# A graph-attention kernel: rounded parts made by GpSimd from an SBUF copy, and side units spread over the ticks of a group

## The chip, the cores and the metric

The kernel runs on one core of a Trainium2 chip. The metric is device time in microseconds. A core has a TensorE (PE, with its weight loads shown as PEld), a VectorE (DVE), a ScalarE (ACT), a GpSimd (POOL) and a SyncE (SP), each with an instruction stream of its own, worked off in order; semaphores order them against each other. Of the engines that compute, TensorE, VectorE and ScalarE work on PSUM here, GpSimd only on SBUF.

## The reference

For each of 8 graphs with 1024 nodes of 512 features, one attention layer of 16 heads of 32 features is computed on relu(layernorm(x)), with the adjacency as an additive bias, and added to x:

```python
h = jnp.maximum(_layernorm(x, axis=-1), 0.0)
q, k, v = (split_heads(h @ W.T) for W in (Wq, Wk, Wv))
a = jnp.einsum('bhnd,bhmd->bhnm', q, k) * D ** -0.5 + (adj + adj)[:, None]
row_nonzero = jnp.any(a != 0, axis=-1, keepdims=True)
a = jnp.where(row_nonzero, a, -jnp.inf)
p = jax.nn.softmax(a, axis=-1)
p = jnp.where(jnp.isnan(p), 0.0, p)
o = jnp.einsum('bhnm,bhmd->bhnd', p, v).transpose(0, 2, 1, 3).reshape(B, N, D)
return x + o @ Wo.T
```

All is float32. The adjacency input is 8 x 1024 x 1024.

## The kernel before

A graph (b) has four groups (g) of four heads (j), a group has eight tiles (t) of 128 query rows. The program of each engine is written out over **ticks**: eight ticks to a tile, so 64 to a group and 256 to a graph. The first and last graph are written out by themselves, graphs 1 to 6 are the body of a loop.

In every even tick TensorE makes the scores of one head and tile (128 x 1024, two products, line 529, written to one of two places in PSUM). VectorE adds the bias and finds the row maximum (line 810), ScalarE takes the exponential (line 650) into SBUF. Ten ticks behind (T_LAG), every tick transposes one 128-wide column block of a tile's four heads (four transposes into `blockT`, line 494, two places), and ScalarE (five blocks of eight, line 619) or VectorE (blocks 1, 3 and 7, line 819) brings it to SBUF into one of eleven rooms of `probsT`. In each tick whose number is 3 modulo 8, TensorE multiplies eight such blocks by v (64 small products, line 504). I call two ticks that begin with an even one a **pair**, and eight from a multiple of 8 a **block of ticks**.

Beside this run the **side units**. All use one place in PSUM, `side`, one after the other; the next may begin only when the one before is out of it (`side_retired`). A unit of kind k, q or vT is a projection in four parts of three products each (line 464), v and hT are one part of four transposes, o (the output projection) four parts of two float32 products (line 480), rT and rB bring the row sums to the layout of the outputs (lines 472 and 475). `plan()` says in which tick of its group each part stands on TensorE: four parts of a projection in four ticks that follow each other, in group 0 two in a tick. The unit is retired in the tick of its last part, at the end of that tick's work, on ScalarE and VectorE.

Products of float32 are made exact enough by splitting a factor into a rounded part (`hi`, fp32r) and the rest (`lo`). For units k, q and hT ScalarE reads `side` and writes the rounded part (lines 575, 597, 608), then VectorE reads `side` again and subtracts it (lines 701, 706), and only then is `side` free. SyncE waits for it, and stacks k and q: sixteen transfers of 64 KB for a unit, from `part_hi` and `part_lo` to `k_stack` or `q_stack` (lines 321 and 331), one group of four for each head j. The scores of a new group begin with q of unit ("q", 0), which is computed in the group before; k is double buffered, q is not. GpSimd only computes 1/sqrt(var + eps) for the layer norm (lines 871 and 874, one column each), in the order of the tiles.

Of the kernel before, what the change touches and what calls it, by code (L numbers as in the profile page):

```python
# [10 lines left out]
P = 128  # L11
# [18 lines left out]
ROOMS = 11  # L30
# [3 lines left out]

def plan():
    def four(s):
        return s, s + 1, s + 2, s + 3

    def two(s):
        return s, s, s + 1, s + 1  # L40

    parts = []
    for g in range(G):
        if g == 0:
            where = {("q", 1): two(1), ("rT", 1): (11,), ("rB", 1): (13,), ("k", 0): two(15), ("vT", 0): two(21),
                     ("v", 0): (24,), ("k", 1): two(29), ("vT", 1): two(35), ("v", 1): (38,), ("q", 0): two(43),
                     ("rT", 0): (47,), ("rB", 0): (49,)}
            for t in range(T):
                where["o", t] = two((4, 6, 8, 18, 26, 32, 40, 52)[t])
        elif g == G - 1:  # L50
            where = {("q", 1): two(1), ("k", 0): four(15), ("k", 1): four(31), ("rT", 1): (37,), ("rB", 1): (39,),
                     ("vT", 0): two(41), ("v", 0): (44,), ("q", 0): four(46), ("vT", 1): four(53), ("v", 1): (58,),
                     ("rT", 0): (59,), ("rB", 0): (61,)}
            for t in range(T):
                where["hT", t] = ((4, 6, 8, 10, 22, 24, 26, 28)[t],)
        else:
# [3 lines left out]
        for unit, slots in sorted(where.items(), key=lambda kv: kv[1][0]):  # L60
            for p, s in enumerate(slots):
                parts.append((g * SLOTS + s, g, unit, p, p == len(slots) - 1))
    return parts
# [15 lines left out]
def ranks(first, last):  # L79
# [8 lines left out]
SPLIT = ("hT", "k", "q")  # L88
SPLITS = [gu for gu in RANK[False, False] if gu[1][0] in SPLIT]

# [14 lines left out]
    tuple((G - 1) * SLOTS + 13 + 2 * (t - 4) + n for n in (0, 1, 4)) for t in range(4, T)]  # L105
# [10 lines left out]
def adj_gnn(nc, x, adj, wq, wk, wv, wo, ident_in, pick_in, out):  # L116
    with ExitStack() as ctx:
# [23 lines left out]
        part_lo = sb("part_lo", [P, D], F32R)  # L141
        k_stack = sb("k_stack", [P, 2, J, N], F32R)
# [57 lines left out]
        side_retired = sem("side_retired")  # L200
        k_stacked = [[sem(f"k_stacked{c}{j}") for j in range(J)] for c in range(2)]
# [49 lines left out]

        def w_slot(g, n):

            return (g * 3 + W_ORDER.index(n) - 3) % 2
# [39 lines left out]


        @block.sync
        def _(sp):
# [17 lines left out]
            def stack_k(buf, c, index, parts=part):  # L315

                hi, lo = parts
                wait_apart(sp, side_retired, index + 1)
# [5 lines left out]
            def stack_q(c, index, used, parts=part):  # L324

                hi, lo = parts
                wait_apart(sp, side_retired, index + 1)
# [31 lines left out]
            stack_k(0, 0, HEAD.index(("k", 0)))  # L359
            stack_k(0, 1, HEAD.index(("k", 1)), first_part["k", 1])  # L360
            wait(sp, side_computed, HEAD.index(("q", 1)) + 1)
            wait(sp, w_kept["q"], 32)
            stack_q(0, HEAD.index(("q", 0)), 0, first_part["q", 0])
# [4 lines left out]
            stack_q(1, HEAD.index(("q", 1)), 0)  # L368
# [9 lines left out]
            def body(b, first, last):  # L378
                for tick in range(BSLOTS):
                    g, group_tick = tick // SLOTS, tick % SLOTS  # L380

                    for gu, u in units_ending(tick - 1, first, last):
# [10 lines left out]
                        if u[0] == "k":  # L393
                            stack_k((gu + 1) % 2, u[1], index)
                        if u[0] == "q":

                            stack_q(u[1], index, b * STEPS + gu * T * J + (T * J // 2 if u[1] == 0 else 0))
# [39 lines left out]
        def _(pe):  # L437
            def side_part(b, g, unit, p, end, index, head=False, bank=side[:, :], behind=0):
# [10 lines left out]
                elif kind in ("k", "q", "vT"):  # L449
# [119 lines left out]
        def _(act):  # L569
            def retire(b, g, unit, index, hi=part[0], head=False, bank=side[:, :]):  # L570

                kind, c = unit
                if kind == "hT":
                    act.wait_ge(side_computed, index + 1)
# [3 lines left out]
                elif kind == "vT":  # L578

                    act.wait_ge(side_computed, index + 1)  # L580
                    nc.scalar.activation(v_sb[:, g % 2, c * 4:(c + 1) * 4, :],
                                         bank[:, :].rearrange("p (i n) -> p i n", i=4), ACT.Copy
                                         ).then_inc(side_retired, 1)
                elif kind == "v":
                    act.wait_ge(side_computed, index + 1)
                    nc.scalar.activation(v_sb[:, g % 2, c * 4:(c + 1) * 4, :],
                                         bank[:, :].rearrange("p (i n) -> p i n", i=4), ACT.Copy
                                         ).then_inc(side_retired, 1)
                elif kind == "k":
                    act.wait_ge(side_computed, index + 1)  # L590
                    if head:
                        wait(act, w_lo_set, c)
                    elif c == 0:
                        stacked(q_stacked[1], b * G + g)
                    else:
                        stacked(k_stacked[0], b * G + g + 1)
# [13 lines left out]
            def stacked(parts, count):  # L610

                for j in range(J):
                    wait(act, parts[j], count * 16 * 4)
# [286 lines left out]
```

## Time and profile before

| | |
|---|---|
| median of 3 runs | 3057.93 us (3057.47 to 3060.61) |
| the profiled execution's own time | 3053.76 us |
| its span, first to last instruction | 3051.9 us |
| mean granted TensorE clock | 0.992 |
| TensorE busy | 2887.2 us (95%) |
| ScalarE busy | 2085.9 us (68%) |
| VectorE busy | 2072.9 us (68%) |
| GpSimd busy | 51.5 us (2%) |
| mean busy share of the 16 DMA engines | 32.6% (the queue that SyncE feeds) |

The page of the profile gives busy time for each engine; ends of matmuls are modelled, and one that is held up in the middle of a merged row makes the row longer. The time from the start of one pair's scores to the start of the next (line 529) is free of that, and the cost of parts is read from it below. One group of the middle of the loop takes 85 to 113 us in this measure, and the graphs of the loop repeat each other closely.

### The profile page before, as it was taken

To read this page: it belongs to the slowest core of one execution; us is meant where nothing else is said; L and a number is where in the kernel's file an instruction comes from. 1 tells how busy PE (TensorE), PEld (TensorE's weight loads), DVE (VectorE), ACT (ScalarE), POOL (GpSimd) and SP (SyncE) were. 2 spreads that over 40 slices of the span, in tenths; PEclk is the share of its full clock that TensorE was granted. 3 is DMA by queue.
4 is the path that set the end of the run, shared out by engine and by line. 5 is a ranking of instruction groups with operands and counts; after the bars stand their busy time and mean duration, and the time that the engine had idled before them with its cause. 6 is when DMAs were issued, how large, how long until landed. Compare 5 with 4: busy or idle time off the path is not lost.

```text
span 3051.9 us, 83148 instructions
## 1 busy us (share of the span) xinstructions
PE 2887.2 (95%) x30272; PEld 2272.9 (74%) x30272; DVE 2072.9 (68%) x3781; ACT 2085.9 (68%) x3716; POOL 51.5 (2%) x132
## 2 busy tenths in 40 slices
PE   6999999999999999999899998999989999999998
PEld 4777777777677776777777777777776777777775
DVE  5667766777567775677756777567775677756774
ACT  4677756777567774777747776577765777657774
POOL 0000000000000000000000000000000000000000
PEclk8999999999999999999999999999999999999999
DMA  7333333224322243223432234322343233432221
GB/s 243 116 80 77 113 115 86 75 71 123 106 81 72 74 134 93 82 67 78 139 88 81 67 88 126 95 74 70 92 119 98 71 77 91 128 89 70 67 54 43
DMA packets 235489, 283.29 MB, mean 93 GB/s; under 512 B 38544, under 2 KB 133904, under 8 KB 234288
## 3 DMA queue, kind: packets, MB, share of 16 engines
q1 hardware_dynamic: 235056, 277.63, 32.6%
q8 instruction: 257, 4.21, 0.6%
q14 instruction: 176, 1.44, 0.2%
HBM read 120.19 MB, written 23.07 MB: 47 GB/s over the span
## 4 chain that ended last, share of the span: by engine, by line
PE 81%; issue 8%; ACT 5%; DVE 4%; SPq 1%; DMA 1%; ACTq 0%; DVEq 0%; POOL 0%; POOLq 0%
PE blockT L494 23%; PE side L464 17%; PE o_acc L504 16%; PE scores L529 15%; PE side L480 7%; ACT probs L650 3%; DVE probsT L819 2%; PE side L475 1%; PE scores L480 1%; ACT probsT L619 1%; SPq L331 1%; DVE hT_lo L706 1%; ACT part_hi L597 1%; ACT hT_hi L575 1%; ACT part_hi L608 0%
## 5 line engine op out<-in xcount | busy, mean ns | idle before, releaser
L810 DVE CUSTOM_DVE_ANT_0 scores<-scores,adj_sb 128x1024 f32<-128x1024 f32 x1024 | 1257.7, 1228 | 671.6 <-PE scores L529 666.4
L650 ACT ACTIVATE probs<-scores,neg_max 128x1024 f32<-128x1024 f32 x1024 | 1145.6, 1119 | 194.4 <-DVE neg_max L810 151.7
L494 PE MATMUL blockT<-ident,probs 128*128 128x128 f32 x8192 | 1177.7, 275 | 52.3 <-DVE probsT L819 47.5
L494 PEld LDWEIGHTS blockT<-ident,probs 128*128 128x128 f32 x8192 | 967.9, 141 | 319.2 <-DVE probsT L819 78.6
L619 ACT ACTIVATE probsT<-blockT 128x512 f32<-128x512 f32 x1280 | 757.3, 600 | 611.7 <-PE blockT L494 587.2
L529 PE MATMUL scores<-k_stack,q_stack 128*128 128x512 f32 x2048 | 736.6, 441 | 61.1 <-issue 26.8
L464 PE MATMUL side<-hT_hi,w_part 128*128 128x512 f32 x1488 | 622.9, 432 | 3.4 <-DMA w_part<-wv_split 3.4
L819 DVE COPY probsT<-blockT 128x512 f32<-128x512 f32 x768 | 525.8, 685 | 107.8 <-PE blockT L494 99.0
L504 PE MATMUL o_acc<-probsT,v_sb 128*32 128x128 f32 x16384 | 500.3, 274 | 0.0
L504 PEld LDWEIGHTS o_acc<-probsT,v_sb 128*32 128x32 f32 x16384 | 431.6, 110 | 62.3 <-issue 60.3
L529 PEld LDWEIGHTS scores<-k_stack,q_stack 128*128 128x128 f32 x2048 | 330.4, 190 | 197.7 <-issue 97.6
L464 PEld LDWEIGHTS side<-hT_hi,w_part 128*128 128x128 f32 x1488 | 283.3, 190 | 41.8 <-issue 3.6
L464 PE MATMUL side<-hT_lo,w_part 128*128 128x512 f32 x744 | 293.3, 394 | 0.0
L480 PE MATMUL side<-wo_sb,oT 128*128 128x512 f32 x448 | 214.1, 600 | 2.4 <-DVE part_lo L701 1.8
L650 ACT ACTIVATION_READ_ACCUMULATOR probs<-scores,neg_max 128x1 f32 x1024 | 207.1, 202 | 0.0
L464 PEld LDWEIGHTS side<-hT_lo,w_part 128*128 128x128 f32 x744 | 143.6, 193 | 5.7
L810 DVE DVE_READ_ACCUMULATOR2_ANT neg_max<- 128x1 f32 x1024 | 144.6, 141 | 0.0
L701 DVE SCALAR_TENSOR_TENSOR part_lo<-side,part_hi 128x512 fp32r<-128x512 f32 x124 | 85.5, 690 | 76.9 <-ACT part_hi L608 44.3
L480 PEld LDWEIGHTS side<-wo_sb,oT 128*128 128x128 f32 x448 | 76.2, 190 | 62.0 <-issue 53.6
L721 DVE TENSOR_TENSOR xbuf<-side,xbuf 128x512 f32<-128x512 f32 x56 | 38.8, 692 | 64.4 <-PE side L480 64.4
L625 ACT ACTIVATE oT<-o_acc 128x512 f32<-128x512 f32 x64 | 38.3, 599 | 33.3 <-PE o_acc L504 32.8
L871 POOL TENSOR_SCALAR var_eps<-moments 128x1 f32<-128x1 f32 x64 | 14.7, 230 | 2540.8 <-DVE moments L680 2540.7
(62 smaller groups left out, 838.2 us busy)
## 6 DMA issues: line engine op xcount, KB each, us to landing
xbuf<-in_x SPq DMA_DIRECT2D x128, 256.0 KB, 3.2
adj_sb<-in_adj SPq DMA_DIRECT2D x64, 512.0 KB, 4.2
k_stack<-part_hi SPq DMA_DIRECT2D x504, 64.0 KB, 2.0
k_stack<-part_lo SPq DMA_DIRECT2D x504, 64.0 KB, 2.0
q_stack<-part_hi SPq DMA_DIRECT2D x504, 64.0 KB, 2.0
q_stack<-part_lo SPq DMA_DIRECT2D x504, 64.0 KB, 2.0
out<-xbuf SPq DMA_DIRECT2D x64, 256.0 KB, 2.1
w_part<-wk_split SPq DMA_DIRECT2D x31, 512.0 KB, 4.4
```

The lines of the kernel that those rows point to most:

```text
L464: last = nc.tensor.matmul(bank[:, :], weights[w], h[:, p, c * D:(c + 1) * D], start=p == 0 and i == 0, stop=p == KC - 1 and i == 2)
L480: last = nc.tensor.matmul(bank[:, :], oT[:, p, c * P:(c + 1) * P], wo_sb[:, p, :], start=p == 0, stop=p == KC - 1)
L494: last = nc.tensor.transpose(blockT[:, mi % 2, j * P:(j + 1) * P], probs[:, t % 2, j, mi * P:(mi + 1) * P], ident[:, :])
L504: last = nc.tensor.matmul(o_acc[j * HD:(j + 1) * HD, (t % 4) * P:(t % 4 + 1) * P], v_sb[:, gi % 2, mi, j * HD:(j + 1) * HD], probsT[:, roo ...
L529: mm = nc.tensor.matmul(scores[:, s % 2, c * D:(c + 1) * D], q_stack[:, j, t * P:(t + 1) * P], k_stack[:, g % 2, j, c * D:(c + 1) * D], st ...
L619: nc.scalar.activation(probsT[:, room(i), :], blockT[:, mi % 2, :], ACT.Copy).then_inc(act_brought, 1)
L625: nc.scalar.activation(oT[:, half_index // 2 % G, half_index % 2 * D:(half_index % 2 + 1) * D], o_acc[:, :], ACT.Copy).then_inc(o_brought, 1)
L650: nc.scalar.activation(probs[:, t % 2, j, :], scores[:, s % 2, :], ACT.Exp, bias=neg_max[:, g % 2, t * J + j:t * J + j + 1], scale=-1.0, a ...
L701: nc.vector.scalar_tensor_tensor(parts[1], bank[:, :], 1.0 if kind == "k" else SCALE / 2, parts[0].bitcast(F32), ALU.mult, ALU.subtract).t ...
L721: nc.vector.tensor_tensor(xbuf[:, c % 4, :], bank[:, :], xbuf[:, c % 4, :], ALU.add).then_inc(side_retired, 1)
L810: nc.vector.tensor_tensor_reduce(out=scores[:, s % 2, :], in0=scores[:, s % 2, :], in1=adj_sb[:, t, :], scale=-2.0, scalar=BIG, op0=ALU.ad ...
L819: nc.vector.tensor_copy(probsT[:, room(i), :], blockT[:, m % 2, :]).then_inc(dve_brought, 1)
```

## The change

For k, q and hT of the steady program ScalarE now copies `side` once to a new SBUF tile `raw` (with the ReLU or the scale), which frees `side`. GpSimd makes the rounded part from `raw`, and then subtracts it from `raw`, in the order of the units. ScalarE waits before the next such copy until GpSimd is done with `raw` (`raw_parted`), SyncE stacks when `raw_parted` is reached, and TensorE waits for it before k of a graph's first group. The waits for the stacking of earlier parts move from ScalarE to GpSimd. VectorE loses these subtractions. The units of the head keep ScalarE and VectorE.

`plan()` is written anew: an order of the units for each group, and for each tick modulo 8 how many parts it may take. In groups 1 and 2 that is one in ticks 0, 1, 4, 6 and 7 and none in 2, 3 and 5. A unit starts two ticks behind the end of the one before it (after an o one tick), and not before a given tick. `probsT` has ten rooms in place of eleven. The layer norm of tiles 4 to 7 moves to other ticks of group 3, and GpSimd's program follows the ticks, as the others do. Retirements stay at the end of the tick of the last part.

The diff, cut to its core:

```diff
-ROOMS = 11
+ROOMS = 10
+RETIRE_AT = {"ACT": {0: (0, 1), 1: (0, 1)}, "DVE": {0: (0, 1), 1: (0, 1)}}
+SMALL = ("v", "rT", "rB", "hT")
+GAP = (1, 2, 2, 2)
 def plan():
-            where = {("q", 1): four(1), ("rT", 1): (9,), ("rB", 1): (13,), ("k", 0): four(15), ("vT", 0): four(21),
-                     ("v", 0): (26,), ("k", 1): four(29), ("vT", 1): four(35), ("v", 1): (40,), ("q", 0): four(43),
-                     ("rT", 0): (49,), ("rB", 0): (51,)}
...
+    orders[1] = [(("q", 1), 0), (("rT", 1), 9), (("rB", 1), 13), (("k", 0), 0), (("vT", 0), 0), (("v", 0), 0),
+                 (("k", 1), 0), (("vT", 1), 0), (("v", 1), 0), (("q", 0), 41), (("rT", 0), 52), (("rB", 0), 55)]
+    orders[2] = orders[1]
...
+    at_tick = {0: (0, 1, 0, 0, 0, 2, 1, 1), 1: (1, 1, 0, 0, 1, 0, 1, 1), 2: (1, 1, 0, 0, 1, 0, 1, 1),
+               3: (1, 1, 1, 0, 1, 1, 1, 1)}
+    at_tick[0] = (2, 2, 1, 0, 2, 2, 2, 2)
...
+        tick, left = 0, at_tick[g][0]
+        for unit, soonest in orders[g]:
+            count = 1 if unit[0] in SMALL else 4
+            if tick < soonest:
+                tick, left = soonest, at_tick[g][soonest % 8]
+            for p in range(count):
+                while left == 0:
+                    tick += 1
+                    left = at_tick[g][tick % 8]
+                parts.append((g * SLOTS + tick, g, unit, p, p == count - 1))
+                left -= 1
+            tick += GAP[g] if unit[0] == "o" else 2
+            left = at_tick[g][tick % 8]
...
-    tuple((G - 1) * SLOTS + 13 + 2 * (t - 4) + n for n in (0, 1, 4)) for t in range(4, T)]
+    tuple((G - 1) * SLOTS + (15, 19, 23, 29)[t - 4] + n for n in (0, 1, 3)) for t in range(4, T)]
...
+        raw = sb("raw", [P, D])
...
+                        if p == 0 and n == "k" and g == 0:
+                            wait(pe, raw_parted, part_index(b - 1, G - 1, ("hT", 4 * c + 3)) + 1)
...
+            def retire(b, gu, unit, index):
+                kind, c = unit
+                act.wait_ge(side_computed, index + 1)
+                if kind in SPLIT:
+                    wait(act, raw_parted, part_index(b, gu, unit))
+                if kind == "hT":
+                    nc.scalar.activation(raw[:, :], side[:, :], ACT.Relu).then_inc(side_retired, 1)
+                elif kind == "k":
+                    nc.scalar.activation(raw[:, :], side[:, :], ACT.Copy).then_inc(side_retired, 1)
+                elif kind == "q":
+                    nc.scalar.activation(raw[:, :], side[:, :], ACT.Copy, scale=SCALE / 2).then_inc(side_retired, 1)
...
+            def split(b, g, unit, index):
+                kind, c = unit
+                n = part_index(b, g, unit)
+                wait_apart(pool, side_retired, index + 1)
...
+                nc.gpsimd.tensor_copy(hi, whole).then_inc(raw_rounded, 1)
+                wait_apart(pool, raw_rounded, n + 1)
+                nc.gpsimd.tensor_tensor(lo, whole, hi.bitcast(F32), ALU.subtract).then_inc(raw_parted, 1)
```

TensorE's program at the end of group 1 of a loop graph, ticks 56 to 59 of 64, before (scores are line 529, transposes 494, products with v 504; register instructions are left out):

```order
L529 MATMUL scores<-k_stack,q_stack 128x512 x2
...
L494 MATMUL blockT<-ident,probs 128x128 x4
...
L494 MATMUL blockT<-ident,probs 128x128 x4
...
L529 MATMUL scores<-k_stack,q_stack 128x512 x2
...
L494 MATMUL blockT<-ident,probs 128x128 x4
...
L494 MATMUL blockT<-ident,probs 128x128 x4
L504 MATMUL o_acc<-probsT,v_sb 32x128 x32
```

The same ticks after the change (scores are now line 561, transposes 526, the products of a side part 496, products with v 536):

```order
L561 MATMUL scores<-k_stack,q_stack 128x512 x2
...
L526 MATMUL blockT<-ident,probs 128x128 x4
L496 MATMUL side<-hT_hi,w_part 128x512
L496 MATMUL side<-hT_lo,w_part 128x512
L496 MATMUL side<-hT_hi,w_part 128x512
...
L526 MATMUL blockT<-ident,probs 128x128 x4
L496 MATMUL side<-hT_hi,w_part 128x512
L496 MATMUL side<-hT_lo,w_part 128x512
L496 MATMUL side<-hT_hi,w_part 128x512
...
L561 MATMUL scores<-k_stack,q_stack 128x512 x2
...
L526 MATMUL blockT<-ident,probs 128x128 x4
L536 MATMUL o_acc<-probsT,v_sb 32x128 x32
```

The last two parts of ("q", 0) stand there now, in ticks 56 and 57, where no side part stood; before they stood in ticks 45 and 46.

VectorE's program around the end of ("q", 0) in group 1 before, with what each row waits for (line 810 is the maximum, 701 the subtraction, 819 brings a block of `probsT`):

```order
L810 ISA scores,neg_max<-scores,adj_sb 128x1024 [waits qk_done]
L810 ISA neg_max 128x1
...
L750 SCALAR_TENSOR_TENSOR keep<-row_sum,keep 128x16 [waits r_step]
...
L701 SCALAR_TENSOR_TENSOR part_lo<-side,part_hi 128x512 [waits hi_split]
...
L819 COPY probsT<-blockT 128x512 [waits pv_done]
```

The subtraction stands between two pieces of the main work. After the change it is on GpSimd, whose program around the change from group 2 to group 3 reads as follows (("q", 0), then ("q", 1), then the first hT):

```order
L931 CAST part_hi<-raw 128x512 [waits side_retired,k_stacked10,k_stacked11,k_stacked12,k_stacked13]
...
L933 TENSOR_TENSOR part_lo<-raw,part_hi 128x512 [waits raw_rounded]
...
L931 CAST part_hi<-raw 128x512 [waits side_retired,q_stacked00,q_stacked01,q_stacked02,q_stacked03]
...
L933 TENSOR_TENSOR part_lo<-raw,part_hi 128x512 [waits raw_rounded]
...
L931 CAST hT_hi<-raw 128x4x128 [waits side_retired]
...
L933 TENSOR_TENSOR hT_lo<-raw,hT_hi 128x4x128 [waits raw_rounded]
```

Each unit is a rounding copy and a subtraction that waits for it; hT no longer has a row on VectorE.

## Rows read from the trace of the kernel before

**Rows 1.** The page, busy time, share of the span and instructions.
```profile
PE 2887.2 (95%) x30272; PEld 2272.9 (74%) x30272; DVE 2072.9 (68%) x3781; ACT 2085.9 (68%) x3716; POOL 51.5 (2%) x132
```

**Rows 2.** Windows: groups 1, 3, 0, then 24 ticks without side parts.
```profile
1260.31:1345.12 84.81, 81.47 (x922) 66.40 (x922) 59.82 (x109) 63.81 (x115) 0.00 (x0) 1.00 0.31 82
1429.98:1525.25 95.27, 85.39 (x955) 70.48 (x955) 69.36 (x130) 69.89 (x126) 3.17 (x8) 1.00 0.45 129
1147.12:1260.31 113.19, 111.36 (x987) 80.92 (x987) 65.33 (x115) 62.24 (x111) 0.00 (x0) 0.98 0.29 81
2949.87:2976.54 26.67, 24.66 (x316) 19.13 (x312) 20.58 (x39) 22.06 (x40) 0.00 (x0) 1.00 0.16 48
```

**Rows 3.** Timeline of TensorE: start, duration, engine, line, what [idle before <-releaser].
```profile
1256.81 0.73 PE L529 MATMUL scores<-k_stack,q_stack 128*128 128x512 f32 x2
...
1258.16 0.71 PE L529 MATMUL scores<-k_stack,q_stack 128*128 128x512 f32 x2
...
1271.07 0.66 PE L494 MATMUL blockT<-ident,probs 128*128 128x128 f32 x4 [0.67 <-DVE probsT L819]
...
1290.15 0.64 PE L529 MATMUL scores<-k_stack,q_stack 128*128 128x512 f32 x2
...
1292.88 0.64 PE L529 MATMUL scores<-k_stack,q_stack 128*128 128x512 f32 x2
...
1294.84 0.71 PE L529 MATMUL scores<-k_stack,q_stack 128*128 128x512 f32 x2
...
1339.74 1.96 PE L504 MATMUL o_acc<-probsT,v_sb 128*32 128x128 f32 x64
1341.62 0.73 PE L529 MATMUL scores<-k_stack,q_stack 128*128 128x512 f32 x2
```

**Rows 4.** Timeline of TensorE: two o parts, a rB part, the loop's end.
```profile
1184.29 1.98 PE L480 MATMUL side<-wo_sb,oT 128*128 128x512 f32 x4
1186.11 0.60 PE L494 MATMUL blockT<-ident,probs 128*128 128x128 f32 x4
...
1517.67 0.66 PE L475 MATMUL side<-rT,pick 32*128 32x128 f32 x4
...
1525.25 1.22 PE L529 MATMUL scores<-k_stack,q_stack 128*128 128x512 f32 x2 [5.39 <-issue]
```

**Rows 5.** Lines: VectorE's subtractions and one over 2048 columns; mean ns.
```profile
L701 DVE SCALAR_TENSOR_TENSOR part_lo<-side,part_hi 128x512 fp32r<-128x512 f32 x124 | 85.5, 690 | 76.9 <-ACT part_hi L608 44.3 <-ACT part_hi L597 32.6
...
L706 DVE SCALAR_TENSOR_TENSOR hT_lo<-side,hT_hi 128x512 fp32r<-128x512 f32 x56 | 38.6, 689 | 10.0 <-ACT hT_hi L575 10.0
...
L763 DVE TENSOR_TENSOR k_stack<-probs,k_stack 128x2048 fp32r<-128x2048 f32 x2 | 4.6, 2292 | 1.5 <-ACT k_stack L632 1.5
```

**Rows 6.** Timeline around ("q", 0) of group 1, and issue to landing.
```profile
1324.55 0.63 PE L529 MATMUL scores<-k_stack,q_stack 128*128 128x512 f32 x2
...
1325.92 0.40 PE L464 MATMUL side<-hT_hi,w_part 128*128 128x512 f32 x1
...
1326.35 0.60 ACT L608 ACTIVATE part_hi<-side 128x512 fp32r<-128x512 f32 x1
...
1326.98 0.69 DVE L701 SCALAR_TENSOR_TENSOR part_lo<-side,part_hi 128x512 fp32r<-128x512 f32 x1 [0.29 <-ACT part_hi L608]
...
1327.36 1.11 ACT L650 ACTIVATE probs<-scores,neg_max 128x1024 f32<-128x1024 f32 x1
...
1327.90 1.15 SPq L331 DMA_DIRECT2D q_stack<-part_hi  x2
...
q_stack<-part_hi SPq DMA_DIRECT2D x504, 64.0 KB, 2.0
```

**Rows 7.** Timeline: GpSimd beside VectorE.
```profile
338.43 0.54 DVE L692 TENSOR_SCALAR xbuf<-xbuf,moments,rstd 128x512 f32<-128x512 f32 x1
338.45 0.57 POOL L874 TENSOR_TENSOR rstd<-var_eps,half 128x1 f32<-128x1 f32 x1
...
338.89 1.23 DVE L810 CUSTOM_DVE_ANT_0 scores<-scores,adj_sb 128x1024 f32<-128x1024 f32 x1
```

More of the change, by code:

```diff
@@ L63, in plan @@
+        assert tick <= SLOTS + 1, (g, tick)
     return parts
@@ L293, in units_ending, with units_due @@
             return [(g, u) for s, g, u, _, end in PLAN if s == tick and end and exists(g, u, first, last)]
+        def units_due(tick, place, first, last, engine):
+            return [gu for late in (1, 0) for gu in units_ending(tick - late, first, last)
+                    if (gu[1][0] in BY_ACT) == (engine == "ACT")
+                    and RETIRE_AT[engine][(tick - late) % 2] == (late, place)]
         @block.sync
@@ L313, in load_w, with stack_k @@
                              ).then_inc(w_loaded[slot], 16)
-            def stack_k(buf, c, index, parts=part):
+            def stack_k(buf, c, done, count, parts=part):
                 hi, lo = parts
-                wait_apart(sp, side_retired, index + 1)
+                wait_apart(sp, done, count)
                 for j in range(J):
@@ L569, in _, with retire_head @@
         def _(act):
-            def retire(b, g, unit, index, hi=part[0], head=False, bank=side[:, :]):
-                kind, c = unit
+            def retire_head(n):
+                (kind, c), bank = HEAD[n], head_bank(n)
+                hi = first_part.get(HEAD[n], part)[0]
+                act.wait_ge(side_computed, n + 1)
                 if kind == "hT":
-                    act.wait_ge(side_computed, index + 1)
                     nc.scalar.activation(hT_hi[:, :, c * P:(c + 1) * P],
@@ L636, in _, with sides @@
                     split_w(SPLIT_AT[n])
-                retire(0, 0, unit, n, first_part.get(unit, part)[0], head=True, bank=head_bank(n))
+                retire_head(n)
+            def sides(b, tick, place, first, last):
+                for gu, u in units_due(tick, place, first, last, "ACT"):
+                    retire(b, gu, u, unit_index(b, first, last, gu, u))
             def body(b, first, last):
@@ L641, in body @@
                     g, t, mi = tick // SLOTS, tick % SLOTS // 8, tick % 8
+                    sides(b, tick, 0, first, last)
                     i = tick - T_LAG
@@ L660, in body @@
                         bring_o(hh, (b * BSLOTS) + i + 1, o_used)
-                    for gu, u in units_ending(tick, first, last):
-                        bb, gg = fed(b, gu, u) if u[0] in ("k", "q", "vT", "v") else (b, gu)
-                        retire(bb, gg, u, unit_index(b, first, last, gu, u))
+                    sides(b, tick, 1, first, last)
             bodies(act, body, lambda: None)
@@ L813, in body @@
                             accum_out=neg_max[:, g % 2, t * J + j:t * J + j + 1]).then_inc(max_done, 1)
+                    sides(b, tick, 0, first, last)
                     i = tick - T_LAG
@@ new lines, in _, with body @@
+            for t in range(T):
+                find_rstd(0, t)
+            def body(b, first, last):
+                for tick in range(BSLOTS):
+                    if not last:
+                        for t, slots in enumerate(NORM_AT):
+                            if slots[1] == tick:
+                                find_rstd(b + 1, t)
+                    for gu, u in units_ending(tick, first, last):
+                        if u[0] in SPLIT:
+                            split(b, gu, u, unit_index(b, first, last, gu, u))
```

142 lines of the change are left out of this document (68 added, 74 removed).

## The prediction, made before the changed kernel ran

> **What bounds the kernel now.** I read the page first. TensorE is busy 95% of the span, VectorE and ScalarE 68% each, GpSimd 2% [rows 1]. So work taken from VectorE is worth nothing by itself. The question is what TensorE spends beyond its own work. Its busy share can't tell, since a merged row grows when it is held up inside. So next I took the timeline of TensorE and measured from the scores of one pair of ticks to the scores of the next. A pair without a side part takes 1258.16 - 1256.81 = 1.35 us, one with a projection part 1294.84 - 1292.88 = 1.96, one with two 1292.88 - 1290.15 = 2.73. The 64 products with v add 1341.62 - 1339.74 = 1.88 [rows 3]. A part thus costs 0.61 to 0.77, about 0.69. Two o parts in one tick cost 1186.11 - 1184.29 = 1.82, so 0.91 each, and rB about 0.6 [rows 4]. A v or hT part is four transposes, of which an empty pair holds eight in the larger half of its 1.35 us: 0.4 each, and rT half of that (my estimates).
>
> A block of eight ticks without side parts therefore holds 4 x 1.35 + 1.88 = 7.3 us of TensorE's work. The third view, windows, shows that such blocks really take 26.67 / 3 = 8.89 us [rows 2]. There ScalarE and VectorE, which alternate with TensorE through two places for scores and two for transposes, set the pace, and 1.6 us of TensorE are lost. Group 1 has 24 projection parts (16.6 us), two v (0.8) and two rT with rB (1.6): 8 x 7.28 + 19 = 77.2 us. It takes 84.81 [rows 2], so 7.6 are lost. Two sorts of loss are seen. The last two blocks of the group hold only rT and rB between them, and so run at the softmax's pace, while others hold five or six parts. And where a unit ends, VectorE first waits for ScalarE's rounded part and then subtracts, with TensorE's next `blockT` behind it: one wait of 0.67 [rows 3] stands just so in the first block. The subtractions' wait for ScalarE is 76.9 us in the kernel, beside 85.5 + 38.6 us of work [rows 5]. Group 3 takes 95.27 and group 0 113.19 [rows 2].
>
> **The change, part by part.**
>
> *The spread.* In groups 1 and 2 each block now gets up to four parts, at ticks 0, 1, 4, 6 and 7 of it, none beside the products in tick 3. By the same pair costs (+0.61 for one part, +1.38 for two) the eight blocks are: four of 7.28 + 1.38 + 2 x 0.61 = 9.88; two with v and three parts, 9.67; the last with two parts of q, rT and rB, 9.46; and the second, with rT and rB alone, 8.1, which I lift to the floor of 8.89. That is 77.2. I leave 0.3 a block for waits in pairs that are still shorter than the softmax's turn (1.96 against 8.89 / 4 = 2.2): 79.6, against 84.8, so -5.2. The bounds of this leftover are nothing and the 0.9 a block of today (7.6 / 8).
>
> Group 3, in the same way: 10.3, 8.9 (floor), 10.5, 10.8, 8.9 (floor), 11.3, 10.4 and 9.5, together 80.6. To that come the loop's end, 5.4 us that no plan touches [rows 4], the leftover of 2.4, and 0.5 for blocks with three hT, where ScalarE has 22.06 / 3 + 3 x 0.6 = 9.2 us of work: 88.9.
>
> Group 0 has 32 o parts (29.1): 58.2 + 16.6 + 2.4 + 29.1 = 106.3 of work. The granted clock of 0.98 there [rows 2], half speed for some microseconds behind the idle loop end, is 2.2 more, and I leave 1.6: 110.1, against 113.2. Little is won, as TensorE is full there already.
>
> *GpSimd's pair of operations.* The trace has no 512-column operation on GpSimd. From below: a two-input operation on one column takes 0.57 [rows 7], two of them 1.1 us. From above: VectorE's subtraction of 2048 columns, 2.29 [rows 5], twice: 4.6. Between them: VectorE's slope is (2292 - 690) / 1536 = 1.04 ns a column, 0.53 for 512, so 0.57 + 0.53 = 1.1 each and 2.2 a pair. I take 2.2, nearest to the row of GpSimd itself. Some 180 pairs are 400 us of an engine that was idle, and each is hidden behind TensorE unless something waits. The Trainium skill (GPSIMD Engine Reference, Performance versus the Vector engine) advises against such work on GpSimd: 4497 ns for 2048 float32 columns of a two-input add, 2293 on VectorE. This trace agrees on VectorE, with 2292 [rows 5]; by the page a subtraction of 512 is an estimated 1.1 us, and the sum would stay as it is.
>
> *Who waits for a pair.* The k parts have many ticks; only two places are close. First, ("q", 0) in groups 1 and 2 moves from ticks 43 to 46 to 54 to 57, and the next group's scores need it. Before, TensorE's last product ended at 1325.92 + 0.40 = 1326.32, ScalarE and VectorE were done at 1327.67, the first transfer went out at 1327.90, and they follow at some 0.62 (two are 1.15 long, and there is a gap) [rows 6]: the four for head 0 are landed at 1327.9 + 3 x 0.62 + 2.0 = 1331.8, 5.5 us behind the unit's end. Now VectorE's 0.69 becomes 2.2 plus a semaphore's 0.1. And the unit ends in an odd tick, in which ScalarE first takes the exponential of scores begun in that pair: 1327.36 + 1.11 is 3.9 behind such scores at 1324.55 [rows 6], while two parts end 2.7 behind them, 1.2 later. So 5.5 - 0.7 + 2.3 + 1.2 = 8.3 us are needed. From tick 58 to the next group stand 1.35 + 1.88, 1.35 + 0.2 and 1.35 + 0.6 = 6.7, and some 0.5 of waits: it is 1 us late. Head 1's four transfers come 2.5 later, its scores 2.7 later, so there is no second wait. That is +1.0 at the start of groups 2 and 3; in group 0 q ends at tick 47, and behind group 3 the loop's 5.4 cover it. SyncE has 16 transfers (10 us) behind that wait, and what follows, ("q", 1), starts six ticks on.
>
> Second, hT units two ticks apart: ScalarE's next copy waits until GpSimd has done with `raw`. 0.6 + 2.2 and two hops are 3.0, against the 2 ticks of 2 to 3 us plus ScalarE's own queue; it about fits, and is in the leftover. GpSimd's waits for stacking leave ScalarE, and cost nothing at either place: the transfers are 10 us and the units 13 or more ticks apart. Layer-norm steps queue behind a pair on GpSimd, and VectorE would wait for them; they are spaced two ticks from their use, also about even. The tenth room costs nothing either: the block that needs it comes behind the products that free it in TensorE's own order.
>
> *VectorE's relief.* 124 us of work and 87 of waits (76.9 + 10.0) [rows 5] leave its queue. This is what lets me take the leftover at 0.3 and not at 0.9; it isn't counted twice.
>
> **The sum.** Group 0 -3.1, group 1 -5.2, group 2 -4.2, group 3: 88.9 + 1.0 = 89.9, -5.4; a graph of the loop -17.9, six of them -107. Graph 0 has no o and gains only in its groups 1 to 3, -15. Graph 7 makes nothing for a following graph in group 3: -12. Together -134 from 3053.8, the profiled execution's own time: 2920. The median of the runs is 4 us above that execution, 0.14%, which I don't add.
>
> **The rivals.**
>
> *A slow pair (A).* If a pair costs 4.6 us, q is 2.4 us later at 14 starts of a group, 34 us, and ScalarE is held before four close copies in each of seven graphs, by about 4.6 + 0.8 - 3 - 1 = 1.4 each, 39; layer norms add some 20. With the sum: 3013. For it speaks that no row shows GpSimd at this width; against it that its fixed cost is 0.57 [rows 7].
>
> *All of the loss goes (B).* Without leftover and late q: 2.4 x 3 + 1.6 + 2 = 11 a graph more, 75: 2845. VectorE's relief speaks for it, the floor of 8.89 with no side unit at all against it.
>
> *GpSimd holds up VectorE (C), the slower side.* If an operation of either engine on SBUF blocks the other's, each pair stops a maximum on VectorE for part of its 2.2 us, and with two places for scores TensorE has about 1 us of slack. So 180 pairs x 1.2 = 216, minus 134: +82, 3136. It decides from 134 / 180 = 0.74 us a pair on. Against it: with GpSimd at work from 338.45 to 339.02, VectorE's SBUF operation took 0.54 and its maximum 1.23 [rows 7], as always; but those were one-column operations. The Trainium skill (SBUF — State Buffer, Who interferes with whom) has a VectorE instruction with two SBUF inputs block against a GpSimd read, and one with at most one not. The maximum reads one from SBUF and one from PSUM; by this rule C doesn't come, and the overlap in the trace agrees.
>
> *The spread doesn't do what it says (D).* The waits of a full block move with the parts, 0.9 a block stays, and the late q eats the floor's gain: within 6 us of before. The pairs with two parts at 2.73 exactly, without waits [rows 3], speak against it.
>
> **How the numbers follow.** The forecast 0.60, B 0.13, A 0.14, D 0.04, C 0.09. The forecast's own range is 2885 to 2965: leftover 0 to 0.9 in half the blocks. The range for all, 2865 to 3015, takes in A and part of B, and leaves out C, D and the rest of B. A measurement of this kernel tells 0.2% (6 us) from no change. Faster: 0.60 + 0.13 + 0.14 = 0.87; the same: 0.04; slower: 0.09.
>
> **What would show it.** Groups 1 and 2 at 79 to 82 us from scores to scores, group 3 near 90, group 0 near 110. No block of a loop graph under 8.9. GpSimd busy near 450 us, with pairs of about 2.2. VectorE near 1950, its maximum still at 1.23. At the start of groups 2 and 3 TensorE's scores wait about 1 us for a transfer. The wait of 5.4 at the loop's end stays. Groups 1 and 2 at 84 or more, or a maximum longer than 1.3, would make the prediction wrong.

## The result, and the profile after

The changed kernel takes 3033.55 us (median of 4 runs, 3028.92 to 3034.72) against 3057.7 us before (4 runs). The ratio is 0.9918, with a 95% interval of 0.9901 to 0.9935: faster by 0.8%, or 24 us, where 134 were forecast. The range from 2865 to 3015 doesn't hold it.

The page after, busy time by engine:

```profile
PE 2879.9 (95%) x30272; PEld 2294.2 (76%) x30272; DVE 1990.9 (66%) x3601; ACT 2096.4 (69%) x3716; POOL 392.4 (13%) x492
```

Beside [rows 1], VectorE fell by 82 us, where 124 us of subtractions left it (more on that at rival C), and GpSimd rose by 341, which is its 180 pairs. TensorE's busy time hardly moved, and its share is 95% as before. That row can't tell where 24 us came from.

The windows over the same three stretches as in [rows 2]: groups 1, 3 and 0 of graph 3, in the columns length, busy time of PE, PEld, DVE, ACT and POOL, granted clock, share of DMA, GB/s:

```profile
1247.84:1329.91 82.07, 80.39 (x922) 66.76 (x923) 58.48 (x106) 65.23 (x117) 7.61 (x8) 1.00 0.29 76
1411.90:1509.90 98.00, 88.12 (x954) 72.87 (x955) 64.01 (x117) 69.05 (x124) 25.85 (x32) 0.95 0.41 119
1135.62:1247.84 112.22, 110.75 (x987) 80.65 (x987) 63.63 (x111) 63.16 (x111) 7.55 (x8) 0.98 0.33 92
```

Group 1 gained 2.7 us (84.8 to 82.1, forecast 79.6), and group 2 about as much (82.0, forecast 80.6). Group 0 gained one (110.1 forecast). Group 3 lost 2.7, where 5.4 should have been won (89.9 forecast). Its granted clock is 0.95 and not 1.00. Where group 3 lost them is seen in the waits of the whole run (engine, line, who was waited for: us in total, times, longest):

```profile
PE scores L561 <- DMA q_stack<-part_lo: 38.2, 23, 4.9
DVE stats L706 <- DMA xbuf<-in_x: 32.1, 8, 4.6
...
PE side L496 <- DVE oT L748: 20.2, 7, 3.4
...
ACT raw L633 <- POOL hT_lo L933: 11.2, 20, 0.8
ACT raw L633 <- POOL part_lo L933: 11.0, 13, 1.1
```

Before, VectorE waited for x once, at the program's start, and of the other four rows none was there:

```profile
DVE stats L675 <- DMA xbuf<-in_x: 3.1, 1, 3.1
```

The timeline of SyncE's queue, VectorE and TensorE in group 3 shows what the second and third rows are:

```profile
1425.76 1.15 SPq L360 DMA_DIRECT2D q_stack<-part_hi  x2
...
1435.47 1.22 SPq L360 DMA_DIRECT2D q_stack<-part_lo  x2
...
1437.04 0.34 SPq L333 DMA_DIRECT2D xbuf<-in_x  x1
...
1439.68 0.69 DVE L706 BATCH_NORM_STATS2 stats<-xbuf 128x6 f32<-128x512 f32 x1 [3.73 <-DMA xbuf<-in_x]
...
1441.52 0.66 DVE L748 TENSOR_TENSOR oT<-side,oT 128x512 f32<-128x512 f32 x1
1441.68 1.11 ACT L683 ACTIVATE probs<-scores,neg_max 128x1024 f32<-128x1024 f32 x1 [2.47 <-DVE neg_max L841]
...
1442.42 0.50 PE L496 MATMUL side<-hT_hi,w_part 128*128 128x512 f32 x1 [2.48 <-DVE oT L748]
...
1444.52 2.77 PE L536 MATMUL o_acc<-probsT,v_sb 128*32 128x128 f32 x64
```

SyncE issues the sixteen transfers of ("q", 1) from 1425.76 to 1436.7. The load of x for tile 4 of the next graph stands behind them. VectorE reaches that tile's layer norm in tick 15 and stands 3.73 us. All that is behind it in VectorE's queue is late: the maximum, for which ScalarE's exponential waits 2.47 us, and `oT`, which has to empty `side` before TensorE's next part, for which TensorE stands 2.48 us. The products with v then take 2.77 us in place of 1.96 [rows 3]. Behind the wait the granted clock had fallen from its higher level (2.4 GHz) to its lower one (1.2): from 1443 to 1446 it is 0.50.

### The profile page after: what moved, and what is told of

The parts are those of the page before. It is cut to its first block, busy times and chain, and to the rows that moved or that the text cites. A ratio compares the mean times of both kernels' runs of the same rounds, so it can differ in the third digit from the quotient of the medians.

```text
span 3027.1 us, 84191 instructions
## 1 busy us (share of the span) xinstructions
PE 2879.9 (95%) x30272; PEld 2294.2 (76%) x30272; DVE 1990.9 (66%) x3601; ACT 2096.4 (69%) x3716; POOL 392.4 (13%) x492
## 4 chain that ended last, share of the span: by engine, by line
PE 80%; SPq 5%; issue 5%; DMA 3%; ACT 3%; POOL 2%; DVE 1%; ACTq 0%; POOLq 0%; DVEq 0%
PE blockT L526 24%; PE side L496 17%; PE scores L561 15%; PE o_acc L536 14%; PE side L512 6%; SPq L360 5%; DMA q_stack<-part_lo 2%; ACT probs L683 1%; POOL part_lo L933 1%; PE scores L512 1%; PE side L507 1%; DMA xbuf<-in_x 1%; POOL part_hi L931 1%; PE side L500 1%; ACT probsT L647 0%
## 5 line engine op out<-in xcount | busy, mean ns | idle before, releaser
L526 PE MATMUL blockT<-ident,probs 128*128 128x128 f32 x8192 | 1206.9, 275 | 9.0 <-DVE probsT L851 5.3
L526 PEld LDWEIGHTS blockT<-ident,probs 128*128 128x128 f32 x8192 | 989.9, 141 | 283.9 <-issue 50.3
L496 PE MATMUL side<-hT_hi,w_part 128*128 128x512 f32 x1488 | 635.9, 437 | 25.7 <-DVE oT L748 20.2
L931 POOL CAST part_hi<-raw 128x512 fp32r<-128x512 f32 x124 | 75.9, 612 | 2145.8 <-ACT raw L637 1247.1
L933 POOL TENSOR_TENSOR part_lo<-raw,part_hi 128x512 fp32r<-128x512 f32 x124 | 159.2, 1283 | 19.5 <-POOL part_hi L931 17.3
L639 ACT ACTIVATE v_sb<-side 128x512 f32<-128x512 f32 x124 | 74.4, 600 | 5.0 <-PE side L496 4.2
L933 POOL TENSOR_TENSOR hT_lo<-raw,hT_hi 128x512 fp32r<-128x512 f32 x56 | 71.9, 1284 | 9.3 <-POOL hT_hi L931 8.7
```

The source lines that it names most:

```text
L496: last = nc.tensor.matmul(bank[:, :], weights[w], h[:, p, c * D:(c + 1) * D], start=p == 0 and i == 0, stop=p == KC - 1 and i == 2)
L526: last = nc.tensor.transpose(blockT[:, mi % 2, j * P:(j + 1) * P], probs[:, t % 2, j, mi * P:(mi + 1) * P], ident[:, :])
L931: nc.gpsimd.tensor_copy(hi, whole).then_inc(raw_rounded, 1)
L933: nc.gpsimd.tensor_tensor(lo, whole, hi.bitcast(F32), ALU.subtract).then_inc(raw_parted, 1)
```

## The experiments

Each run is compared with the kernel before on the same chip; its median stood at 3056.4 to 3060.6 there. Times of groups are from scores to scores: for each block of ticks the median over the six graphs of the loop, and a group is the sum of its eight blocks.

**Which half of the change gives what.** The first run takes the plan alone, with ScalarE and VectorE as they were:

```diff
 # the kernel before, with
+ plan() and NORM_AT of the changed kernel
```

> The kernel before with the changed kernel's plan and layer-norm ticks alone; ScalarE and VectorE make the parts, eleven rooms. Theory (the spread brings the gain of groups 1 and 2, and the ticks of group 3 cost it back): groups 1 and 2 at 82 to 83 us, group 3 at 96 to 98, time 3025 to 3045 us. Rival (VectorE's relief brings it): groups 1 and 2 stay at 84 to 85 and group 3 goes to 98 or more, since a subtraction now stands in more blocks; 3060 to 3080 us.

Measured: 3015.71 us, ratio 0.9861 (0.9846 to 0.9876). Groups 1 and 2 are at 82.0 and 81.9, group 3 at 94.2, group 0 at 114.1. The time is below the span that either theory gave, by 9 us. The spread alone wins 42 us, more than the whole change. The theory's 96 to 98 for group 3 missed: the ticks cost it less when GpSimd isn't there. Now the other half, GpSimd's parts with the old plan:

```diff
 # the changed kernel, with
+ plan() and NORM_AT of the kernel before
```

> The changed kernel with the old plan and the old layer-norm ticks; GpSimd makes the parts from raw. Theory (spread): without it the two empty blocks of a group stay at the softmax's pace; groups 1 and 2 at 83.5 to 84.5, group 3 at 93 to 95, 3035 to 3055 us. Rival (VectorE's relief): groups 1 and 2 at 82 and the whole at 3030 or less.

Measured: 3032.7 us, ratio 0.9916 (0.9902 to 0.9929); groups 1 and 2 at 84.0, group 3 at 95.3. It is a little better than the theory's span. GpSimd's parts alone win 25 us. So the two halves win 42 and 25, and together 24: they get in each other's way. VectorE's wait for x is 10.2 us in the first, 11.2 in the second, and 32.1 with both. The plan puts the layer norm nearer to ("q", 1): in group 3 of graph 3 it comes due 16.2 us behind that unit's last product in the kernel before and 14.7 in the first run. GpSimd has the parts ready 3.3 us behind that product, where ScalarE and VectorE had them after 1.35, so the transfers start later.

**The late load.** Two runs take the wait away from two sides. The first moves the layer norm:

```diff
-    tuple((G - 1) * SLOTS + (15, 19, 23, 29)[t - 4] + n for n in (0, 1, 3)) for t in range(4, T)]
+    tuple((G - 1) * SLOTS + (19, 21, 25, 29)[t - 4] + n for n in (0, 1, 3)) for t in range(4, T)]
```

> The changed kernel, with the layer norm of tiles 4 to 7 beginning in ticks 19, 21, 25 and 29 of group 3 in place of 15, 19, 23 and 29. Theory (VectorE stands in tick 15 before the load of x for tile 4, which SyncE issues only behind the sixteen transfers of (q, 1)): VectorE's waits for x fall from 32 to under 3 us, group 3 from 97 to 91 to 92, half-speed stretches in it go, 2990 to 3000 us. Rival (group 3 is slow for its three hT units in a block, held by the one raw buffer): group 3 stays at 96 to 97, time as the changed kernel's.

Measured: 2999.04 us, ratio 0.981 (0.9796 to 0.9823). The waits for x are 3.1 us in all, which is the first load of the program; group 3 is at 93.1, its worst pair at 5.5 us in place of 8.8. The other leaves the layer norm where it is and moves the transfers:

```diff
+                        if u[0] == "q" and (u[1] == 0 or gu != G - 1 or last):
...
                             load_x(b + 1, u[1] + 4, False)
+                            if u[1] == 1:
+                                stack_q(1, raw_parted, part_index(b, G - 1, ("q", 1)) + 1,
+                                        b * STEPS + (G - 1) * T * J)
```

> The changed kernel, with the sixteen transfers of (q, 1) in group 3 issued by SyncE behind the loads of x for tiles 4 and 5 (tick 9 of the group) and not in tick 5; the layer norm stays in its ticks. Theory (the queue behind SyncE): the load for tile 4 goes out about 7 us sooner, VectorE doesn't wait in tick 15, group 3 at 91 to 93, 2990 to 3003 us; small waits may come where k waits for the stacking in tick 22. Rival (the load itself is slow, or hT is held by raw): group 3 at 96 to 97.

Measured: 2996.65 us, ratio 0.9794 (0.9781 to 0.9808), group 3 at 92.4. SyncE's order was the cause: the same transfers behind two loads, and 37 us come back, more than the change had won. (The medians of the changed kernel and of this run are 36.9 apart; each kernel's own runs spread over some 6 us, and the two profiled executions are 29 apart.) The rival had group 3 stay at 96 to 97. Group 3 remains 2.5 us above the forecast; the raw buffer, further down, is the rest of it.

**What GpSimd is worth with the loads in time.** The same move of the transfers in the kernel that has the plan alone:

```diff
 # the kernel of the first run (the plan alone), with
+                            if u[1] == 1:
+                                stack_q(1, unit_index(b, first, last, G - 1, ("q", 1)),
+                                        b * STEPS + (G - 1) * T * J)
```

> The spread alone (ScalarE and VectorE make the parts), with the transfers of (q, 1) in group 3 behind the loads of x, as in the run before. It tells what GpSimd's parts are worth once the loads are in time. Theory (GpSimd's relief of VectorE is worth about 1.3 us in groups 1 and 2, and the late q takes the same back; in group 0 it is worth 1.5, in group 3 nothing): 3000 to 3008 us, a little above 2997. Rival (the parts on GpSimd are worth much): 3015 or more.

Measured: 3011.03 us, ratio 0.9841 (0.9828 to 0.9855). That is 14 us above the run with GpSimd's parts (2996.65), some 3 more than the theory gave, so these parts do pay. In groups 1 and 2 they don't: 81.8 and 82.0 here, 82.1 and 82.0 there. The sixth block of ticks takes 11.3 us here and 10.4 with GpSimd, since no subtraction stands before `probsT` on VectorE, and the fourth 10.6 and 10.2; the last takes 9.7 here and 11.0 there. What VectorE's relief gives within a group, the late q takes at its end. The 14 us are won in group 0 (115.1 and 112.3): in the profiled executions its six in the loop are 13.5 us shorter.

**The late q.** ("q", 0) ends in tick 53 in place of 57:

```diff
-    at_tick = {... 1: (1, 1, 0, 0, 1, 0, 1, 1), 2: (1, 1, 0, 0, 1, 0, 1, 1), ...
+    at_tick = {... 1: (1, 1, 0, 0, 1, 1, 1, 1), 2: (1, 1, 0, 0, 1, 1, 1, 1), ...
-    (("k", 0), 0) ... (("k", 1), 0) ... (("q", 0), 41), (("rT", 0), 52), (("rB", 0), 55)
+    (("k", 0), 16) ... (("k", 1), 32) ... (("q", 0), 48), (("rT", 0), 57), (("rB", 0), 60)
```

> The changed kernel with the loads of x first, and in groups 1 and 2 a plan with parts also in ticks 5, 13, 21 and so on, so that (q, 0) ends in tick 53 and not 57; the last block of a group then holds rT and rB only. Theory (the late q costs 1.3 to 1.5 us at the start of groups 2 and 3): TensorE's waits for q_stack at these starts go, from 45 us to under 10, groups 1 and 2 at 81 to 81.5 (0.4 of it given back by the emptier block), 2980 to 2990 us. Rival (the softmax's pace takes the place of that wait): 82 again, 2995 to 3000.

Measured: 2984.4 us, ratio 0.9755 (0.9742 to 0.9769), groups 1 and 2 at 81.2 and 81.0. The waits:

```profile
PE scores L563 <- DMA q_stack<-part_lo: 44.7, 24, 5.7
```

in the run with the loads first, and

```profile
PE scores L563 <- DMA q_stack<-part_lo: 23.5, 6, 5.6
```

here. The expectation of under 10 was wrong: it had left out the loop's ends, where some wait has stood all along ([rows 4]) and a transfer is now among what it ends on. By the timelines of the scores, 7 of the 24 waits, 29.5 us, stood at the start of graphs 1 to 7, and the 6 that are left stand there too. The other 17, 15.2 us, stood in groups 2 and 3, and all are gone, with 12 us of time.

**The one raw buffer.** Two buffers in turn. For the space `probsT` has nine rooms:

```diff
-ROOMS = 10
+ROOMS = 9
-        raw = sb("raw", [P, D])
+        raw_two = sb("raw", [P, 2, D])
...
-                    wait(act, raw_parted, part_index(b, gu, unit))
+                    wait(act, raw_parted, part_index(b, gu, unit) - 1)
+                    raw = raw_of(gu, unit)
```

> The changed kernel with the loads of x first, and two raw buffers used in turn; for the space probsT has nine rooms and not ten. Theory (ScalarE is held by the one raw buffer where hT units are two ticks apart, and TensorE behind it): the second block of group 3 from 11.15 to about 9.5 us, the third from 12.2 to 11, group 3 from 92.4 to 89.5 to 90.5, 2975 to 2985 us. Rival (GpSimd's own rate holds them, or nine rooms cost): no gain, 2992 to 3005.

Measured: 2975.02 us, ratio 0.9724 (0.971 to 0.9737), 22 us below the run that it starts from. Group 3 goes from 92.4 to 89.5, its second block from 11.15 to 10.1 and its third from 12.2 to 11.4. The waits of ScalarE's copies for GpSimd, 22 us in the changed kernel, are gone from the list. Here is how the units ran in the changed kernel:

```profile
1424.25 1.28 POOL L933 TENSOR_TENSOR part_lo<-raw,part_hi 128x512 fp32r<-128x512 f32 x1 [0.18 <-POOL part_hi L931]
...
1425.56 0.60 ACT L633 ACTIVATE raw<-side 128x512 f32<-128x512 f32 x1 [1.07 <-POOL part_lo L933]
...
1426.29 0.65 PE L477 MATMUL side<-ident,xbuf 128*128 128x128 f32 x4 [0.98 <-ACT raw L633]
```

and in this run:

```profile
1403.64 1.29 POOL L940 TENSOR_TENSOR part_lo<-raw,part_hi 128x512 fp32r<-128x512 f32 x1 [0.18 <-POOL part_hi L938]
1403.76 0.61 ACT L639 ACTIVATE raw<-side 128x512 f32<-128x512 f32 x1
```

There ScalarE starts when GpSimd has ended its subtraction, and TensorE behind it. Here ScalarE writes the other buffer while GpSimd is at work. That nine rooms suffice agrees with the prediction's reason why ten cost nothing.

**Both of them.**

```diff
 # the changed kernel, with the loads first (stack_q moved), and
-ROOMS = 10
+ROOMS = 9
+        raw_two = sb("raw", [P, 2, D])
+    at_tick = {... 1: (1, 1, 0, 0, 1, 1, 1, 1), 2: (1, 1, 0, 0, 1, 1, 1, 1), ...
```

> Both: two raw buffers with nine rooms, and (q, 0) earlier, with the loads of x first. Theory (the two waits are independent): the sum of the two gains, 2960 to 2975 us. Rival (one hides the other): no better than the better of the two.

Measured: 2963.33 us, ratio 0.9686 (0.9673 to 0.97). Moving the loads first gives 36.9 from the changed kernel, the two together 33.3, where 12.3 + 21.6 = 33.9 would be their sum: they are independent. This is the fastest kernel of the study that computes all, 3.1% below the kernel before and 2.3% below the changed one.

**Whose the rest is.** Groups 1 and 2 were still at 81 us where the prices of [rows 3] and the floor give 77.2. Maximum and exponential work on half of the columns, so half of the softmax is left out, and VectorE and ScalarE have far less to do:

```diff
-        nc.scalar.activation(probs[:, t % 2, j, :], scores[:, s % 2, :], ACT.Exp,
+        nc.scalar.activation(probs[:, t % 2, j, 0:D], scores[:, s % 2, 0:D], ACT.Exp,
-        out=scores[:, s % 2, :], in0=scores[:, s % 2, :], in1=adj_sb[:, t, :], scale=-2.0,
+        out=scores[:, s % 2, 0:D], in0=scores[:, s % 2, 0:D], in1=adj_sb[:, t, 0:D], scale=-2.0,
```

> The kernel with two raw buffers and the earlier (q, 0), but row maximum and exponential over 512 of the 1024 columns of a row: half of the softmax is left out, so VectorE and ScalarE are much lighter. It asks whose the leftover in groups 1 and 2 is (81.1 measured in that kernel, 77.2 by the prices of parts and the floor). If the softmax's pace makes it, groups 1 and 2 fall to 77 us or below, blocks without many parts go from 9.2 to 8 us, and group 0 from 112 to 107 to 108. If the prices were too low (TensorE's own work and the order of its weight loads), groups 1 and 2 stay at 79.5 or more and group 0 at 111 or more.

Measured: 2905.72 us, ratio 0.9503 (0.9465 to 0.9541). The kernel no longer computes the whole result; it is run for its time alone. The windows of groups 1, 3 and 0 in this run:

```profile
1203.09:1282.80 79.71, 79.71 (x925) 66.86 (x924) 43.78 (x105) 50.35 (x115) 7.59 (x8) 1.00 0.31 81
1362.49:1449.69 87.20, 83.28 (x958) 70.58 (x956) 48.46 (x118) 55.68 (x126) 25.54 (x32) 1.00 0.46 132
1092.03:1203.09 111.06, 110.60 (x986) 81.33 (x987) 47.37 (x111) 49.46 (x111) 7.53 (x8) 0.97 0.34 95
```

Group 1 is busy on TensorE for all of its 79.71 us. A merged row can hide a wait, but in this window the list of waits names none of its products, and in the whole run its scores wait 3 times for ScalarE's exponential, where it was 46 times in the full kernel. Of the 81.1 of the full kernel only 1.4 are the softmax's pace, and in group 0 some 2 of 112. The timeline shows that most prices were too low (starts of the scores of the first five pairs, and of the next):

```profile
1203.09 0.71 PE L566 MATMUL scores<-k_stack,q_stack 128*128 128x512 f32 x2
...
1205.92 0.64 PE L566 MATMUL scores<-k_stack,q_stack 128*128 128x512 f32 x2
...
1209.24 0.73 PE L566 MATMUL scores<-k_stack,q_stack 128*128 128x512 f32 x2
...
1212.07 0.63 PE L566 MATMUL scores<-k_stack,q_stack 128*128 128x512 f32 x2
...
1213.33 0.71 PE L566 MATMUL scores<-k_stack,q_stack 128*128 128x512 f32 x2
...
1215.06 0.74 PE L566 MATMUL scores<-k_stack,q_stack 128*128 128x512 f32 x2
```

Two parts behind a pair without one cost 2.83, where 2.73 was taken. The pair with the products costs 3.32, where 1.35 + 1.88 = 3.23 was taken. The fourth pair holds nothing and is a cheap one, 1.26, because a part stands ahead of it. The fifth holds rT and takes 1.73, where 1.35 + 0.2 was taken. Four of the five are 0.1 to 0.2 above their price and one is 0.1 below. Part of the 79.7 is this run's plan and no wrong price: with the earlier ("q", 0) more pairs hold two parts, and by the same prices TensorE's own work in it is 76.9 us, in the changed kernel's 76.4. So the prices miss 2.8 us over the 32 pairs of the group.

## Why the prediction was wrong, point by point

Three steps failed. The largest is an omission: SyncE's queue behind the transfers of ("q", 1) was not followed, and the late load cost 37 us. The step on hT units two ticks apart ("it about fits") cost 22. And TensorE's own work was taken from the prices of single pairs and came out 9 to 10 us a graph too low. The signs by which the prediction wanted to be judged did not catch this. Groups 1 and 2 came at 82, the edge of the 79 to 82, the maximum stayed at 1.23 us and the shortest block of a loop graph took 9.1 us; group 3 at 97.1, where 90 was expected, was the sign that failed. VectorE was busy for 1991 us and not 1950, GpSimd for 392 and not 450.

**What bounds the kernel** was right in kind: TensorE is full, and what counts are its waits. The gain that this leaves was sized too high. The prediction had group 1 waste 7.6 us, from prices of a few pairs [rows 3] and four estimates. The half softmax shows some 79.7 us of TensorE's own work in a group, in a plan that costs half a microsecond more, so 5 to 6 were wasted. In group 0 it shows 110.2 at the median, which is the whole of the 110.1 that I forecast with the softmax in it. The row of 2.73 was one of two kinds: in the run with half of the softmax a pair with two parts takes 2.73 when a part stands directly ahead of it, and 2.81 to 2.89 when none does, and the spread makes more of the second kind. In the changed kernel a pair with one part takes 1.95 and 2.06 in the same way.

**The spread** did what it says. With all else as before it wins 42 us, and groups 1 and 2 go to 82.0, where 79.6 was forecast without the late q. The two empty blocks of the group were the right place.

**GpSimd's pair** was sized right: 2.2 us forecast. It takes 0.61, a gap of 0.18 and 1.28, 2.1 in all. Here the two bounds were far apart (1.1 and 4.6), and the choice near the lower one had one row behind it. By the mean of its group:

```profile
L931 POOL CAST part_hi<-raw 128x512 fp32r<-128x512 f32 x124 | 75.9, 612 | 2145.8 <-ACT raw L637 1247.1
...
L933 POOL TENSOR_TENSOR part_lo<-raw,part_hi 128x512 fp32r<-128x512 f32 x124 | 159.2, 1283 | 19.5 <-POOL part_hi L931 17.3
```

The Trainium skill (GPSIMD Engine Reference, Performance versus the Vector engine) gives 4497 ns for a two-input operation on 2048 float32 columns, an estimated 1.12 us for 512; this trace has 1.28.

**The late q** was right in place and in size. The transfers were to be landed 8.3 us behind the unit's end and TensorE to stand 1 us. In group 1 of graph 3 the unit ended at 1321.8 and the next group's first scores started at 1329.91, 8.1 us later:

```profile
1323.52 0.61 POOL L931 CAST part_hi<-raw 128x512 fp32r<-128x512 f32 x1 [19.86 <-ACT raw L637]
...
1324.31 1.28 POOL L933 TENSOR_TENSOR part_lo<-raw,part_hi 128x512 fp32r<-128x512 f32 x1 [0.18 <-POOL part_hi L931]
...
1325.82 1.15 SPq L360 DMA_DIRECT2D q_stack<-part_hi  x2
...
1329.91 0.72 PE L561 MATMUL scores<-k_stack,q_stack 128*128 128x512 f32 x2 [1.12 <-DMA q_stack<-part_lo]
```

Over groups 2 and 3 of the six graphs of the loop such waits are 1.05 us in the mean (in the run with the loads first). Taking them away gives back 12 us, against the 14 in the sum. Two terms inside the 8.3 missed and nearly made up for each other: ScalarE's copy ended 1.0 us behind the unit, 0.8 sooner than forecast, and from there to the end of `part_lo` it took 2.7 us and not 2.3, because GpSimd started 0.65 us behind the copy.

**hT units two ticks apart** were called about even and put into the leftover. That failed: ScalarE waits up to 1.1 us for GpSimd, and the second buffer is worth 22 us, which no term of the sum held. The step weighed 3.0 us of unit against 2 to 3 us of ticks "plus ScalarE's own queue". But that queue is ordered: while ScalarE waits, the exponential behind it waits too.

**SyncE's queue** is the step that is missing. The prediction looked behind the transfers of ("q", 0) on SyncE, and found nothing close. It didn't look behind those of ("q", 1), where in group 3 the loads of x stand, each needed by a layer norm whose tick the change moved. That is 37 us, the largest single wait in the miss.

**The sum of the miss.** 3033.6 measured and 2920 forecast are 114 us apart. The late load is 37 of them and the raw buffer 22, which leaves 55. The half softmax has the own work of groups 0 to 3 at 110.2, 79.7, 79.7 and 87.1. The prediction's prices, with the slow clock and the loop's end, had 108.5, 76.4, 76.4 and 85.4: 10 us a graph too little, 70 over seven (one of the 10 is the plan of that run). Against that, leftover and floor had set some 11.5 a graph for the softmax's pace, where the fastest kernel (112.0, 81.1, 81.0 and 89.2) shows 6.6: 34 too much. So some 36 of the 55 are own work of TensorE that I took for waiting. Of the other 19 the traces assign most. The forecast stands beside the profiled execution and the miss beside the median, which was 3033.6 where the profiled execution took 3028.9: 5 us. And the sum took the group times of graph 3 for all: 378.1 us a graph, where the loop's six graphs took 2259.2 in the kernel before, 9 less than six times that; group 3 of graph 6, behind which the loop ends for good, took 89.8 there and not 95.3. In graph 0, too, group 3 took 88.3 before, so less could be won: the graph won 5 us and not 15. These are estimates from one execution of each kernel, and they needn't add up to the last microsecond.

**The rivals.** A was a slow pair. The pair was about as fast as forecast, but one of A's costs, ScalarE held before close copies, came at 2.1 us already. B was out of reach: with half of the softmax gone the kernel still takes 2906 us, and B gave 2845. C, GpSimd holding up VectorE, has a small true core. The maximum stayed at 1.23 us. But a two-input operation of VectorE on SBUF, of 16 columns, doubled in its mean:

```profile
L784 DVE TENSOR_TENSOR rinv_parts<-rinv_parts,keep 128x16 f32<-128x16 f32 x64 | 21.3, 333 | 0.0
```

It takes 168 ns in the run with the spread alone, and 0.97 us once in group 3 of graph 3: from 1424.59 to 1425.56, while GpSimd's subtraction ran from 1424.25 to 1425.53. The Trainium skill (SBUF — State Buffer, Who interferes with whom) says that a VectorE instruction with two SBUF inputs blocks against a GpSimd one that reads SBUF, and one with a single such input outside the two-port modes doesn't; the 333 ns and the unchanged maximum agree with it. The prediction had left out the condition on the two-port modes, and two kinds with one tensor of SBUF as input were held as well: the normalising of `xbuf`, 540 ns before, has a mean of 580 and once takes 1.53 us, and a cast is told of below. (No run shows in which mode they ran.) All this is small: of the subtractions' 124 us 105 overlapped nothing else on VectorE, so without them it was busy for 1967.5 us before, and it was for 1990.9 after, 23 more, of which `rinv_parts` times `keep` (11), the subtraction on `rinv_parts` (from 168 to 242 ns, 5) and `xbuf` (3) are some 18. D didn't come.

## What to carry to other kernels

When a change moves a unit in time, walk the queue that carries its transfers, and ask of everything issued behind them when it is needed; here sixteen small transfers (11 us of one queue) in front of one load cost more than the change won. A copy that frees one engine's buffer only hands the wait on when the copy has a single buffer: give it two, or keep the units farther apart than the slower engine's time. And before a plan is valued by TensorE's spare time, measure TensorE's own work with the other engines made light, since prices read from single pairs leave out what their neighbours hid.

## What the runs showed of the hardware beyond that

That a two-input operation of VectorE on 16 columns is held to GpSimd's end, 0.97 us in place of 0.17, was new to me, and is told above. A one-input cast of 16 columns is held too where it meets GpSimd's work. In the changed kernel one of the 64 does, and the mean is 170 ns, as before; in the fastest kernel 40 of them do, and the mean is 402, with a longest of 1.2 us.

```profile
L792 DVE CAST rinv_parts<-rinv_parts 128x16 fp32r<-128x16 f32 x64 | 25.7, 402 | 0.6
```

Waits of 0.9 to 2.5 us on TensorE were in some places followed by a stretch at the lower clock. In group 3 of graph 3 of the changed kernel there are two before the loop's end: from 1412.2 to 1415.4 the granted clock is 0.50, behind a wait of 0.92 us for the late q, and from 1443 to 1446, behind the one of 2.48. The group's mean granted clock was 0.95, and 0.99 in the fastest kernel. Such a wait can so cost more than its own length. Most of the 37 us is wait all the same: the mean granted clock over the span was 0.986 in the changed kernel, 0.988 with the loads first and 0.99 with the layer norm late, and a missing share costs at most that share of the span, an estimated 42, 36 and 30 us. The two profiled executions are 29 and 30 us shorter than the changed kernel's, so at most some 6 and 12 of that are clock.
